# Recommendation model on one core: the output layer's weighting moved from TensorE to VectorE

**Profile.** One profiled execution on the slowest core, in us unless ns is written; L12 is line 12 of the kernel. 1 busy time (PEld: TensorE's weight loads), 2 busy tenths in 40 slices (PEclk: granted clock), 3 DMA queues, 4 the chain that ended last, 5 costly groups with the idle time before them and its releaser, 6 DMA issues.

```text
span 615.0 us, 18176 instructions
## 1 busy us (share of the span) xinstructions
PE 564.8 (92%) x8145; PEld 538.5 (88%) x8145; DVE 214.7 (35%) x493; ACT 239.6 (39%) x507; POOL 396.9 (65%) x421
## 2 busy tenths in 40 slices
PE   0997269989999899999999999999999999999997
PEld 0675269978899899999999999999999999999997
DVE  6764535632341333232333134133413232213111
ACT  1773524543432343243434243244424342424232
POOL 5777777777777777777777777777777777200000
PEclk9999669999999999999999999999999999999999
DMA  6655647995349343754367434933394437400420
GB/s 128 159 115 120 166 80 228 339 341 125 53 71 309 58 54 55 249 134 56 52 161 223 54 54 75 307 55 53 54 283 98 56 53 205 146 3 1 173 102 2
DMA packets 35604, 77.66 MB, mean 126 GB/s; under 512 B 8140, under 2 KB 24028, under 8 KB 30740
## 3 DMA queue, kind: packets, MB, share of 16 engines
q0 software_dynamic: 13312, 27.29, 27.3%
q1 hardware_dynamic: 21496, 49.01, 23.1%
q10 hardware_dynamic: 720, 0.21, 0.2%
HBM read 68.08 MB, written 8.40 MB: 124 GB/s over the span
## 4 chain that ended last, share of the span: by engine, by line
PE 44%; POOL 40%; issue 13%; DMA 1%; ACT 1%; DVE 1%; DVEq 0%
POOL gathered L510 40%; PE acc L743 36%; PE unit L799 3%; PE bank L782 3%; DMA gathered<-table,row_of 1%; PE bank L757 1%; PE unit L813 1%; ACT feats L679 1%; ACT h L650 0%; DVE feats L518 0%; ACT acc L651 0%; DVE feats L517 0%; ACT h L647 0%; DVE h L572 0%; DVE prods L525 0%
## 5 line engine op out<-in xcount | busy, mean ns | idle before, releaser
L510 POOL DMA_INDIRECT gathered<-table,row_of x416 | 396.2, 952 | 129.7 <-issue 126.5
L743 PE MATMUL acc<-h,wt 128*128 128x256 f32 (+1 forms) x2232 | 299.0, 290 | 2.1 <-DVE h L572 1.7
L743 PEld LDWEIGHTS acc<-h,wt 128*128 128x128 f32 x2232 | 277.9, 191 | 8.5 <-DVE h L572 2.5
L650 ACT ACTIVATE h<-acc,bias 128x256 fp32r<-128x256 f32 (+1 forms) x104 | 51.0, 490 | 236.9 <-PE acc L743 236.9
L572 DVE TENSOR_TENSOR h<-acc,h 128x256 fp32r<-128x256 f32 (+1 forms) x104 | 46.2, 445 | 272.5 <-ACT acc L651 257.9
L743 PE MATMUL acc<-x,wt 126*128 126x256 f32 (+2 forms) x768 | 99.0, 287 | 1.4 <-DVE x L557 1.3
L743 PEld LDWEIGHTS acc<-x,wt 126*128 126x128 f32 (+2 forms) x768 | 95.0, 194 | 2.2 <-DVE x L557 1.7
L782 PE MATMUL bank<-eye,gathered 128*128 128x128 f32 x416 | 53.4, 278 | 15.5 <-ACT feats L679 12.4
L782 PEld LDWEIGHTS bank<-eye,gathered 128*128 128x128 f32 x416 | 46.4, 142 | 19.3 <-issue 15.2
L799 PEld LDWEIGHTS unit<-feats 128*27 128x27 f32 x4096 | 43.8, 106 | 19.5 <-issue 8.2
L799 PE MATMUL unit<-feats 128*27 128x26 f32 x4096 | 52.0, 194 | 9.4 <-issue 7.0
(11 more groups left out here) (49 smaller groups left out, 193.4 us busy)
## 6 DMA issues: line engine op xcount, KB each, us to landing
wt<-split_t SPq DMA_DIRECT2D x21, 1024.0 KB, 6.7
raw<-w_t SPq DMA_DIRECT2D x17, 512.0 KB
split_t<-wt SPq DMA_DIRECT2D x8, 1024.0 KB, 10.4
wt_fourth<-split_t SPq DMA_DIRECT2D x8, 1024.0 KB, 6.0
gathered<-table,row_of POOLq DMA_INDIRECT x416, 3.4
raw<-w_d SPq DMA_DIRECT2D x1, 512.0 KB
feats<-xT SPq DMA_DIRECT2D x4, 104.0 KB
rows<-idx SPq DMA_DIRECT2D x1, 208.0 KB, 2.7
```

Source lines behind the costliest of these rows:

```text
L510: nc.gpsimd.indirect_dma_start(gathered[:, t % SLOTS, c, :], None, table, bass.IndirectOffsetOnAxis(row_of[:, t, c:c + 1], 0)).then_inc(ga ...
L650: nc.scalar.activation(parts[0], source, ACT.Relu, bias=b)
L743: mm = nc.tensor.matmul(result, strip[0:height, a, k, :], given[0:height, b, k, :], start=(n == 0 and (a, b) == (0, 0)), stop=(n == len(bl ...
```

**Starting point.**

| | us |
|---|---|
| median of 3 runs | 616.69 |
| lowest, highest | 614.34, 616.75 |
| span of the profiled execution | 615.0 |
| TensorE matmul busy | 564.8 (92%) |
| TensorE weight load busy | 538.5 (88%) |
| GpSimd busy (gathers) | 396.9 (65%) |
| ScalarE busy | 239.6 (39%) |
| VectorE busy | 214.7 (35%) |
| L757 matmuls, all eight output steps | 7.70 (x64 records) |

**Task.**

```python
fm = emb_table[jnp.arange(N_CAT)[None, :], cat_idx]
h = jax.nn.relu(dense_x @ Wd1 + bd1)
h = jax.nn.relu(h @ Wd2 + bd2)
dense = jax.nn.relu(h @ Wdf + bdf)
Z = jnp.concatenate([fm, dense[:, None, :]], axis=1)
S = jnp.einsum('bie,bje->bij', Z, Z)
iu, ju = np.triu_indices(N_CAT + 1, k=1)
x = jnp.concatenate([S[:, iu, ju], dense], axis=-1)
x = jax.nn.relu(x @ Wt1 + bt1)
x = jax.nn.relu(x @ Wt2 + bt2)
x = jax.nn.relu(x @ Wt3 + bt3)
x = jax.nn.relu(x @ Wt4 + bt4)
return jax.nn.sigmoid(x @ Wo + bo)
```

**Change tried.** VectorE multiplies block 0 of `h4` by the first column of `wo` in place, once its ReLU is done; when block 1 is there it multiplies that by the second column, adds block 0 and writes the sum into block 1. TensorE then multiplies that one block by a column of ones, so a part has two matmuls of the output layer instead of four. The step waits for the sum (`h4_summed`) where it waited for ScalarE's ReLU (`acc_read`). A column of ones is set at the start.

```diff
@@ -297,6 +297,7 @@
         eye = sb("eye", [P, P])
         bias = sb("bias", [P, BIASES])
         wo_s = sb("wo_s", [P, 2])
+        ones = sb("ones", [P, 1])
         bo_s = sb("bo_s", [P, 1])
         row_of = sb("row_of", [P, TILES, CATS], U32)
         y = sb("y", [P, len(PARTS), CHUNK // P])
@@ -324,6 +325,9 @@
         cat_step = sem("cat_step")
         rows_set = sem("rows_set")
         unit_zeroed = sem("unit_zeroed")
+        ones_set = sem("ones_set")
+        h4_scaled = sem("h4_scaled")
+        h4_summed = sem("h4_summed")
         wide_h = sem("wide_h")
         wide_ready = sem("wide_ready")
         low_w = sem("low_w")
@@ -531,6 +535,7 @@
                 nc.vector.tensor_tensor(row_of[:, tiles], kept, first_row[:, tiles], ALU.add).then_inc(cat_step, 1)
 
             nc.vector.memset(unit[:], 0.0).then_inc(unit_zeroed, 1)
+            nc.vector.memset(ones[:], 1.0).then_inc(ones_set, 1)
 
             dve.wait_ge(cat_step, 4 * 2)
             nc.vector.memset(rows_flat, 0.0).then_inc(rows_set, 1)
@@ -571,6 +576,16 @@
                     else:
                         nc.vector.tensor_tensor(parts[1], given, parts[0].bitcast(F32), ALU.subtract
                                                 ).then_inc(low_y, 1)
+                if kind == "strip" and step[2] == "t4":
+
+                    part = PARTS.index(step[1])
+                    dve.wait_ge(acc_read, now["acc"] + 1)
+                    if step[3] == 0:
+                        nc.vector.tensor_scalar(h4[:, 0, :], h4[:, 0, :], wo_s[:, 0:1], None, ALU.mult).then_inc(h4_scaled, 1)
+                    else:
+                        dve.wait_ge(h4_scaled, part + 1)
+                        nc.vector.scalar_tensor_tensor(h4[:, 1, :], h4[:, 1, :], wo_s[:, 1:2], h4[:, 0, :],
+                                                       ALU.mult, ALU.add).then_inc(h4_summed, 1)
                 if kind == "rest":
                     dve.wait_ge(rest_h, 1)
                     nc.vector.scalar_tensor_tensor(wide_x[64:128, WIDE:B], wide_x_raw[64:128, WIDE:B], 1.0,
@@ -747,15 +762,14 @@
                     mm.then_inc(acc_done, 1)
                 if kind == "out":
 
-                    h4_at = max(n for n in range(at) if STEPS[n][0] == "strip" and STEPS[n][2] == "t4")
-                    pe.wait_ge(acc_read, SO_FAR[h4_at + 1]["acc"])
+                    pe.wait_ge(ones_set, 1)
+                    pe.wait_ge(h4_summed, now["out"] + 1)
 
                     pe.wait_ge(even_bank_read, upto(now["bank"], odd=False))
                     pe.wait_ge(odd_bank_read, upto(now["bank"], odd=True))
                     for h in range(CHUNK // P):
-                        for k in range(2):
-                            mm = nc.tensor.matmul(out_sums[:, h:h + 1], h4[:, k, h * P:(h + 1) * P], wo_s[:, k:k + 1],
-                                                  start=(k == 0), stop=(k == 1))
+                        mm = nc.tensor.matmul(out_sums[:, h:h + 1], h4[:, 1, h * P:(h + 1) * P], ones[:],
+                                              start=True, stop=True)
                     mm.then_inc(out_done, 1)
                 if kind in HALVES:
                     if kind == "flip" and now["out"] and step[2:] == (0, 0):
```

**Estimate beforehand.** GpSimd's gathers were taken to bound the kernel until about 336 us, TensorE after. Four steps at 0.47 us (1.9 us) plus 0.05 us at the end, about 2 us, gave 614.7 us, range 612.2 to 617.0.

**Effect.** About level: a run takes 0.37% less time than it did.

| | before | after |
|---|---|---|
| median, us | 616.69 | 614.43 |
| lowest, highest (13 runs each), us | 614.34, 618.98 | 612.94, 615.84 |
| span of the profiled execution, us | 615.0 | 613.8 |

The change is 2.26 us faster by the medians; the ratio is 0.9963, 95% interval 0.9947 to 0.9978, which is 1.4 to 3.3 us. The stretches of the output step alone answer to the earlier trace rows; columns are the stretch, its length, PE and PEld busy with the records, PEclk, DMA share and GB/s.

What follows compares the result with a forecast made beforehand.

Steps and rivals of the forecast that it cites:

- Half of the output step's matmul records go: Output steps on TensorE: eight matmul records in 0.95 us, half of them removed, saving 0.47 us a step.
- VectorE's sum stays hidden in the middle: Middle output steps: sum ready at 364.41 us, first matmul at 364.66 us, so 0.25 us to spare.
- The way to a slower time that the prediction named: Sum about 1 us late in all four steps, losing some 0.5 us each: about 618.7 us; slower 0.06.
- The end, where nothing hides the sum: Last output step: TensorE waits 0.42 + 0.05 us longer, saves 0.52 us, leaving 0.05 us gained.
- Only the output steps behind the gather that lands at 336 us count: Before about 336 us GpSimd's gathers set the pace; four later steps give 4 x 0.47 = 1.9 us.
- The sum, put right: Total gain over the kernel: 1.9 us from four steps plus 0.05 us at the end, about 2 us or 0.3%.
- the spread of before, 2.4 us in three runs: Whole time: earlier runs spread over 2.4 us, more than the gain; a change beyond 0.5% would need that spread.

**Why the prediction was right in its number, and where its sum was wrong.**

The forecast was 614.7 us, 2 us faster, and 614.43 us came, 2.26 us faster (1.4 to 3.3). The main cause is the one forecast: TensorE is what ends the kernel, and each output step takes 0.50 us of it instead of 0.95. With the repeated loads of `t2`'s weights (the reloads) left out of both kernels, which removes TensorE's stalls for code behind 206 us, the change is still 1.84 us faster (613.94 against 615.78 us). There the price of a step works both ways: doing the four matmuls of four middle steps twice, 3.8 us more of TensorE, cost 4.4 us (620.20 us), and taking half of them out of every step without adding VectorE's sum (this leaves out block 0 of `h4`) brought the time to 612.13 us. The change itself, measured a second time with its reloads, gave the same ratio, 0.9963.

- Half of the output step's matmul records go, 0.47 us a step: right; 0.45 us was measured.
- VectorE's sum stays hidden in the middle, with 0.25 us to spare: right; the sum ended at 365.50 us, 0.13 us before TensorE loaded its first weights and 0.25 us before its first matmul, at 365.75, which came as long after the ReLU as before the change. With VectorE's sum added while TensorE kept its four matmuls, again without the reloads, the time was 615.88 us, against 615.78 without the sum (uncertain by a microsecond). The way to a slower time that the prediction named, a sum that is late in every step, did not occur.
- The end, where nothing hides the sum, gains 0.05 us: wrong by 0.15 us. The end lost 0.1 us: it takes 1.24 us from ReLU to sigmoid instead of 1.14. The sum took 0.48 us where a like operation had taken 0.42, TensorE began 0.08 us after it instead of 0.05, and its two matmuls took 0.58 us, not half of 1.05.
- Only the output steps behind the gather that lands at 336 us count, four of them and the end: wrong. The wait at 336 us in the one trace read was 0.47 us long and belonged to that execution. In the trace of the change and in ten of the twelve traces of other kernels and repeats the last gather wait is at about 205 us, and six middle steps lie behind it; the other two have no gather wait that late. With the first three steps' matmuls done twice and no reloads, which by that step of the argument costs nothing, the time rose from 615.78 to 617.90 us.
- The sum, put right, is six steps at 0.45 less 0.1 at the end: 2.6 us. That the forecast of 2 us, with two steps too few, lies nearer to the 2.26 us measured (1.84 without the reloads) is in part luck, since the interval of 1.4 to 3.3 us holds both. Some of the difference, if there is one, can be seen in traces: the faster TensorE stood 2.16 us waiting for a gather, its granted clock fell from 2.4 to 1.2 GHz for 3.41 us, and 1.3 us were lost. With a wait of 1.19 us in another execution of the same kernel it did not fall. How often this happens over all executions was not measured, so that it explains the difference is an inference.
- The prediction took the spread of before, 2.4 us in three runs, as plain scatter. Much of it has a cause: TensorE stalls of 0.2 to 3.4 us when its code lands late while the weight reloads run. All 21 such stalls behind 206 us end 1.27 to 1.57 us after a load of code has landed, and without the reloads there were none; the standard deviation of the kernel before fell from 1.7 to 0.9 us. Pushing its instructions on by half a load of code, 128 of them, in time in which TensorE waits anyway, cost 2.3 us (619.54 against 617.29 us). In the traces such stalls were 3.4 us when TensorE's two matmuls were taken out alone with the reloads in place (617.07 us, no gain to be seen); without the reloads the same edit gave 612.13 us.

**What to carry to other kernels.**

Where a chain changes hands from gathers to TensorE, ask how long the last wait was before counting which steps count: the wait of 0.47 us was an accident of one execution, found in none of the thirteen other traces, and the steps ahead of it still paid. A gain of a few tenths of a per cent in a long unrolled stream can be hidden by stalls for code; take away the transfers that compete with it, on both kernels, and compare again. Work moved to an idle engine was free in the middle, where other work of the busy engine stands ahead of its use, and cost its whole length at the end. There TensorE's four matmuls, begun on the half that is ready while ScalarE does the other, were 0.53 us shorter than the sum and two matmuls.

**What the runs showed of the hardware that was not expected.**

- TensorE stalls for code beside heavy transfers: 10.0 us in all behind 206 us in the worst trace, single stalls up to 3.40 us, each ending 1.27 to 1.57 us after a load of code has landed; none behind 206 us in the six traces without the 29 weight reloads.
- TensorE's granted clock was 1.2 GHz for 3.41 us around the end of a gather wait of 2.16 us inside an otherwise full stretch, which cost 1.3 us, and stayed at 2.4 GHz in another execution of the same kernel with a wait of 1.19 us.
- Inserting some 128 instructions where TensorE waits anyway moved the whole time by 0.4% (0.12 to 0.68).
